# Gate spread as 32-row matmuls into shared PSUM banks, with the expert mix kept in SBUF

**Profiler page.** The page is one execution under the profiler, slowest core; times in us unless marked ns, Lnnn a source line. Parts: engine busy times, 40 slices in busy tenths (PEclk is TensorE's granted clock), DMA queues, the critical chain, the costliest instruction groups (busy, mean ns, idle before and its releaser), DMA issues.

```text
span 2889.4 us, 65724 instructions
## 1 busy us (share of the span) xinstructions
PE 2803.7 (97%) x14409; PEld 2063.7 (71%) x14409; DVE 2675.5 (93%) x6036; ACT 2633.6 (91%) x5003; POOL 2107.3 (73%) x1615
## 2 busy tenths in 40 slices
PE   5999999999999999999999999999999999999998
PEld 4777777777777777777777777777777777777775
DVE  5999999999999999999999999999999999999998
ACT  5999999999999999999999999999999999999997
POOL 4777777777777777777777777777777777777775
PEclk9999999999999999999999999999999999999999
DMA  3444444444444444444444444444444444444443
GB/s 110 156 149 151 146 146 146 150 151 152 149 146 148 152 150 151 146 146 152 150 152 147 146 146 146 146 146 146 146 152 150 153 147 146 149 151 151 149 146 109
DMA packets 179161, 423.87 MB, mean 147 GB/s; under 512 B 14212, under 2 KB 14600, under 8 KB 178952
## 3 DMA queue, kind: packets, MB, share of 16 engines
q1 hardware_dynamic: 178952, 422.11, 43.8%
HBM read 212.36 MB, written 209.72 MB: 146 GB/s over the span
## 4 chain that ended last, share of the span: by engine, by line
PE 87%; DVE 6%; issue 4%; ACT 2%; DVEq 1%; SPq 0%; POOLq 0%; DMA 0%; POOL 0%; ACTq 0%
PE ps_y L791 34%; PE ps_tok L791 17%; PE ps_out L791 17%; PE ps_gate L845 12%; PE ps_logits L816 3%; PE ps_logits L814 3%; DVE ps_gate L709 1%; DVE tok_lo L699 1%; DVE acc L709 1%; DVE acc L716 1%; ACT y L509 1%; DVE ps_gate L716 1%; ACT gate_parts L495 0%; DVE gate_parts L686 0%; DVEq L294 0%
## 5 line engine op out<-in xcount | busy, mean ns | idle before, releaser
L420 POOL TENSOR_TENSOR out_ring<-out_ring,x_ring 128x1024 f32<-128x1024 f32 x400 | 961.7, 2404 | 352.7 <-ACT out_ring L527 345.1
L509 ACT ACTIVATE y<-ps_y,shift 128x512 f32<-128x512 f32 x1600 | 1061.2, 694 | 0.7 <-PE ps_y L791 0.7
L412 POOL TENSOR_TENSOR x_lo<-x_ring,x_hi 128x1024 fp32r<-128x1024 f32 x400 | 963.9, 2410 | 11.2 <-ACT x_hi L454 11.2
L709 DVE TENSOR_TENSOR ps_gate<-y,ps_gate 128x512 f32<-128x512 f32 x1200 | 826.3, 689 | 60.1 <-PE ps_gate L845 54.7
L791 PE MATMUL ps_y<-tok_hi,wT_hi 128*128 128x512 f32 x1600 | 698.1, 436 | 0.4 <-ACT y L509 0.4
L845 PE MATMUL ps_gate<-gates_T,select 128*128 128x256 bf16 x3200 | 627.3, 278 | 47.2 <-DVE acc L709 43.5
L791 PE MATMUL ps_y<-tok_lo,wT_hi 128*128 128x512 f32 x1600 | 628.8, 393 | 0.0
L791 PE MATMUL ps_y<-tok_hi,wT_lo 128*128 128x512 f32 x1600 | 627.6, 392 | 0.0
L527 ACT ACTIVATE out_ring<-ps_out,shift 128x512 f32<-128x512 f32 x800 | 553.8, 692 | 5.6 <-PE ps_out L791 5.6
L716 DVE TENSOR_TENSOR acc<-ps_gate,acc 128x512 f32<-128x512 f32 x800 | 548.4, 685 | 0.1
L845 PEld LDWEIGHTS ps_gate<-gates_T,select 128*128 128x128 bf16 x3200 | 184.3, 98 | 487.1 <-issue 351.1
(11 more groups left out here) (75 smaller groups left out, 4245.9 us busy)
## 6 DMA issues: line engine op xcount, KB each, us to landing
x_ring<-in_x_dram SPq DMA_DIRECT2D x320, 640.0 KB, 5.1
out_dram<-out_ring SPq DMA_DIRECT2D x320, 640.0 KB, 3.4
ew_raw<-in_L_conv_ew_dram SPq DMA_DIRECT2D x1, 2304.0 KB, 10.6
w_raw<-in_L_conv_w_dram SPq DMA_DIRECT2D x2, 128.0 KB, 10.7
bn_v<-in_L_conv_bn_v_dram SPq DMA_DIRECT2D x1, 0.5 KB
bn_v<-in_L_conv_ebn_v_dram SPq DMA_DIRECT2D x1, 2.0 KB
bn_v<-in_L_conv_bn_v_dram SPq DMA_DIRECT2D x1, 1.0 KB
bn_g<-in_L_conv_bn_g_dram SPq DMA_DIRECT2D x1, 0.5 KB
```

Of the source, the lines that this page charges most:

```text
L412: nc.gpsimd.tensor_tensor(x_lo[:, o % 2], x_ring[:, :, place(o)], x_hi[:, o % 2].bitcast(F32), ALU.subtract).then_inc(x_lo_made, 1)
L420: nc.gpsimd.tensor_tensor(out_ring[:, :, place(o)], out_ring[:, :, place(o)], x_ring[:, :, place(o)], ALU.add).then_inc(res_added, 1)
L509: nc.scalar.activation(y[:, e], ps_y[:, e % 2], ACT.Silu, bias=shift[:, 1 + e:2 + e])\
L709: nc.vector.tensor_tensor(where, y[:, e], ps_gate[:, bank(o, e)], ALU.mult).then_inc(mix_step, 1)
```

**Starting point.**

| what | before |
|---|---|
| time, median of 3 | 2892.41 us |
| profiled execution, span | 2889.4 us |
| PE busy | 2803.7 us (97%) |
| DVE busy | 2675.5 us (93%) |
| ACT busy | 2633.6 us (91%) |
| POOL busy | 2107.3 us (73%) |
| chain that ended last | PE 87%, DVE 6%, issue 4%, ACT 2% |
| spread matmuls (L845) | 3200, 278 ns each |

**Task.**

```python
x_in = silu(bn1(einsum('bchw,oc->bohw', x, w1)))          # 256 -> 128 channels
tokens = x_in.transpose(0, 2, 3, 1).reshape(-1, 128)
logits = tokens @ router_w.T + router_b                    # E = 4
probs = softmax(logits)
topw, topi = top_k(probs, 2)
topw = topw / sum(topw)
wd = zeros((N, 4)).at[arange(N)[:, None], topi].set(topw)  # gates
ye = silu(ebn(einsum('nc,eoc->neo', tokens, ew[:, :, :, 1, 1])))
out_moe = einsum('neo,ne->no', ye, wd)
x_out = silu(bn3(einsum('bchw,oc->bohw', out_moe, w3)))    # 128 -> 256 channels
return x_out + x
```

**Change tried.** The gate tiles of experts 0 and 2 now lie in the first 256 columns of both PSUM banks, those of experts 1 and 3 in the last 256; each half of the chunk has its own bank. A spread matmul reads only the 32 rows of its quarter, so the two halves of an expert use different row groups of the TensorE array. One call spreads two experts (four matmuls), and there are two calls a chunk: the first waits for the last add of the chunk before, the second for `add` 1 of its own chunk. The mix goes to a new SBUF tile instead of PSUM, ScalarE reads it from there, and its low part is made on GpSimd. The orders of the lists of VectorE and TensorE change as shown.

```diff
--- before.py
+++ after.py
@@ -126,6 +126,7 @@
         tok_lo = sb("tok_lo", [P, TOK_SLOTS, CHUNK], F32R)
         y = sb("y", [P, E, CHUNK])
         acc = sb("acc", [P, E - 1, CHUNK])
+        mix = sb("mix", [P, 2, CHUNK])
         mix_hi = sb("mix_hi", [P, 2, CHUNK], F32R)
         mix_lo = sb("mix_lo", [P, 2, CHUNK], F32R)
 
@@ -266,10 +267,14 @@
 
             return pairs(i, o, len(SIDE_OPS), SIDE_AT[name])
 
-        def bank(o, e):
-
-
-            return 1 - o % 2 if e == 2 else o % 2
+        def gate_of(e):
+
+
+            return ps_gate[:, :, e % 2 * HALF:(e % 2 + 1) * HALF]
+
+        def halves(tile):
+
+            return tile.rearrange("p (h c) -> p h c", h=2)
 
         def rounds(i, o):
 
@@ -412,6 +417,13 @@
                     nc.gpsimd.tensor_tensor(x_lo[:, o % 2], x_ring[:, :, place(o)], x_hi[:, o % 2].bitcast(F32),
                                             ALU.subtract).then_inc(x_lo_made, 1)
 
+            def low_mix(i, o, n):
+
+                if exists(n):
+                    pool.wait_ge(mix_hi_made, count(i, o, 1, 1))
+                    nc.gpsimd.tensor_tensor(mix_lo[:, o % 2], mix[:, o % 2], mix_hi[:, o % 2].bitcast(F32),
+                                            ALU.subtract).then_inc(mix_lo_made, 1)
+
             def residual(i, o, n):
 
                 if exists(n):
@@ -434,6 +446,7 @@
 
                 side_gate(*at(2), 0)
                 side_gate(*at(2), 1)
+                low_mix(*at(-1))
                 residual(*at(-2))
                 split_x(*at(5))
 
@@ -516,7 +529,7 @@
                     if has_before(n, 2):
                         for j in range(CO):
                             act.wait_ge(out_done[j], count(i, o - 2, 1, 1))
-                    nc.scalar.activation(mix_hi[:, o % 2], ps_gate[:, bank(o, E - 1)], ACT.Copy).then_inc(mix_hi_made, 1)
+                    nc.scalar.activation(mix_hi[:, o % 2], mix[:, o % 2], ACT.Copy).then_inc(mix_hi_made, 1)
 
             def output_silu(i, o, n, j):
 
@@ -704,23 +717,18 @@
 
                 if exists(n):
                     dve.wait_ge(y_made, count(i, o, E, e + 1))
-                    dve.wait_ge(gate_spread, count(i, o, E, e + 1))
-                    where = acc[:, 0] if e == 0 else ps_gate[:, bank(o, e)]
-                    nc.vector.tensor_tensor(where, y[:, e], ps_gate[:, bank(o, e)], ALU.mult).then_inc(mix_step, 1)
+                    dve.wait_ge(gate_spread, count(i, o, E // 2, e // 2 + 1))
+                    where = halves(acc[:, 0]) if e == 0 else gate_of(e)
+                    nc.vector.tensor_tensor(where, halves(y[:, e]), gate_of(e), ALU.mult).then_inc(mix_step, 1)
 
             def add(i, o, n, e):
 
                 if exists(n):
                     dve.wait_ge(mix_step, count(i, o, MIX_STEPS, MIX_NEEDS[e]))
-                    where = acc[:, e] if e < E - 1 else ps_gate[:, bank(o, e)]
-                    nc.vector.tensor_tensor(where, ps_gate[:, bank(o, e)], acc[:, e - 1], ALU.add).then_inc(mix_step, 1)
-
-            def low_mix(i, o, n):
-
-                if exists(n):
-                    dve.wait_ge(mix_hi_made, count(i, o, 1, 1))
-                    nc.vector.tensor_tensor(mix_lo[:, o % 2], ps_gate[:, bank(o, E - 1)], mix_hi[:, o % 2].bitcast(F32),
-                                            ALU.subtract).then_inc(mix_lo_made, 1)
+                    if e == E - 1 and has_before(n, 2):
+                        dve.wait_ge(mix_lo_made, count(i, o - 2, 1, 1))
+                    where = acc[:, e] if e < E - 1 else mix[:, o % 2]
+                    nc.vector.tensor_tensor(halves(where), gate_of(e), halves(acc[:, e - 1]), ALU.add)                        .then_inc(mix_step, 1)
 
             def lead_in(i, o, n):
                 def at(by):
@@ -742,19 +750,18 @@
 
                 mul(*at(0), 0)
                 gate(*at(2), 0)
-                low_mix(*at(-1))
                 mul(*at(0), 1)
                 gate(*at(2), 1)
                 add(*at(0), 1)
+                gate(*at(2), 2)
+                gate(*at(2), 3)
                 mul(*at(0), 2)
-                gate(*at(2), 2)
+                gate(*at(2), 4)
                 add(*at(0), 2)
-                gate(*at(2), 3)
                 mul(*at(0), 3)
-                gate(*at(2), 4)
                 gate(*at(2), 5)
+                add(*at(0), 3)
                 low_tokens(*at(4))
-                add(*at(0), 3)
 
             run_steps(dve, step, lead_in)
 
@@ -826,25 +833,23 @@
                     product(ps_y[:, e % 2], KC + e, [tok_hi[:, o % TOK_SLOTS]], [tok_lo[:, o % TOK_SLOTS]])\
                         .then_inc(expert_done, 1)
 
-            def spread(i, o, n, e):
-
-                if exists(n):
-                    if e == 0:
+            def spread(i, o, n, two):
+
+
+                if exists(n):
+                    if two == 0:
                         pe.wait_ge(gate_step, made(i, o, "turned_gates"))
-
-
-                    if e == 0 and has_before(n, 1):
-                        pe.wait_ge(mix_step, count(i, o - 1, MIX_STEPS, MIX_ADD[2]))
-                    if e == 1:
-                        pe.wait_ge(mix_step, count(i, o, MIX_STEPS, MIX_MUL[0]))
-                    if e == 2 and has_before(n, 1):
-                        pe.wait_ge(mix_lo_made, count(i, o - 1, 1, 1))
-                    if e == 3:
+                        if has_before(n, 1):
+                            pe.wait_ge(mix_step, count(i, o - 1, MIX_STEPS, MIX_ADD[3]))
+                    else:
                         pe.wait_ge(mix_step, count(i, o, MIX_STEPS, MIX_ADD[1]))
-                    for part in range(2):
-                        last = nc.tensor.matmul(ps_gate[:, bank(o, e), part * HALF:(part + 1) * HALF],
-                                                select[:, (o % 2 * 2 + part) * E + e],
-                                                gates_T[:, o // 2 % PAIRS], start=True, stop=True)
+                    for e in (2 * two, 2 * two + 1):
+                        for part in range(2):
+                            q = o % 2 * 2 + part
+                            rows = slice(q * BLOCK, (q + 1) * BLOCK)
+                            last = nc.tensor.matmul(ps_gate[:, part, e % 2 * HALF:(e % 2 + 1) * HALF],
+                                                    select[rows, q * E + e], gates_T[rows, o // 2 % PAIRS],
+                                                    start=True, stop=True)
                     last.then_inc(gate_spread, 1)
 
             def output(i, o, n, j):
@@ -877,11 +882,9 @@
                 expert(*at(0), 2)
                 router(*at(3))
                 expert(*at(0), 3)
+                output(*at(-2), 1)
                 spread(*at(0), 1)
-                output(*at(-2), 1)
-                spread(*at(0), 2)
                 conv(*at(4))
-                spread(*at(0), 3)
 
             run_steps(pe, step, lead_in)
```

**After the run.** Slower: a run takes 24.5% more time than it did.

The changed kernel took 3602.06 us (median of 4 runs, 3599.25 to 3602.53) against 2892.47 us: the ratio is 1.245, 95% interval 1.243 to 1.247. The prediction had the side right and the time too low: 3370 us, in a range of 3120 to 3500 us.

What follows compares the result with a forecast made beforehand. The prediction took a new loop of waits from add 3 through the next first spread to bound the kernel, TensorE idling some 1.7 us a chunk: 400 x 8.2 = 3280, plus about 90, is 3370 us, range 3120 to 3500.

Steps and rivals of the forecast that it cites:

- a ring of waits: First spread waits for the previous chunk's add 3, following multiplies wait for that spread: about 8.2 us a chunk.
- the sum: Row durations added from one first spread to the next: 8.0 to 8.3 us for even, 8.1 to 8.5 for odd chunks.
- even chunks: Between first spreads: 3.9 us through add 1, second spread 0.3, convolution through signs 2.8, then 1.0; sum 8.0 to 8.3.
- The odd chunk: Between first spreads 8.1 to 8.5 us: 2.9 through output, 1.6 to 1.9 through high-gates copy, then 3.5 to 3.7.
- the loop turns: Start, end and 40 loop turns took 108 us before; about 90 us was added to the 400 chunks.
- the saving on TensorE: Spread halves on separate row groups and banks may run together, saving about 0.5 us a chunk.
- the way to the other side: Unseen slack lets TensorE keep pace and most spread saving: 6.5 us a chunk, 2700 us; faster by over 0.2%: chance 0.12.
- GpSimd's idle time: GpSimd takes the mix's low part, about 1.2 us, into idle time; VectorE loses 0.65 us.

**Why the prediction had the side right and the time too low.**

The prediction was 8.2 us a chunk for 400 chunks plus 90 us, 3370 us in all, and at most 3500. Measured were 3602 us, 710 more than before.

**The main cause of the 710 us is a ring of waits.** All gate tiles of a chunk share two PSUM banks after the change, so the first spread of a chunk waits for the last add of the chunk before, and the multiplies that lead to the next last add wait for that spread. TensorE used to pass through this place almost without waiting and set the pace with 6.96 us a chunk. When the kernel before got this single wait and nothing else, it took 3230 us, 338 us more: VectorE, which had been busy 6.7 of every 6.96 us, then stood 1.0 to 1.3 us in each chunk for spreads and logits that came later. In the changed kernel the ring takes 8.60 us for an even and 8.38 us for an odd chunk, on average 8.49, which is 1.53 us over 6.96 and 400 times that is 612 us of the 710. The prediction named this ring; that step was right. Why the wait itself can't simply be loosened, no run here shows. The Trainium skill ("PSUM — Partial Sum Buffer", section "PSUM bank collisions raise a hardware error") says that two engines must not be in the same bank and the same 32 partitions at once, even at other columns; by that, half of a shared bank can't be filled while VectorE works in the other half.

**The lists lengthen the ring in two places, and both were in the sum.** In even chunks the second spread of two experts waits for add 1; the convolution stands behind it, then token SiLU, high tokens, signs and second_logit, and only then the last add. With the convolution put ahead of that spread the even chunk fell from 8.60 to 7.71 us (the odd one from 8.38 to 7.95) and the kernel from 3602 to 3312 us. In odd chunks VectorE stands before mul 2 until ScalarE has copied the high gates, behind the last two SiLUs. With the gate operations at their old places the odd chunk fell from 8.38 to 7.32 us and the kernel to 3329 us. These two gains and the 338 us of the wait overlap, and can't be added up. A kernel with both undone was not run, so what the shared banks alone would cost in it stays open.

**What was mis-sized: even chunks.** The sum had 8.0 to 8.3 us and the trace has 8.60. The lines on which this rests, the first from the kernel before and the others from the kernel after:

```profile
1508.46 0.48 PE L791 MATMUL ps_tok<-x_hi,wT_hi 128*128 128x512 f32 x1
...
1803.48 0.45 DVE L650 STREAM_TRANSPOSE turned_logits<-ps_logits 128x256 f32<-128x256 f32 x1 [0.66 <-PE ps_logits L823]
...
1804.93 0.30 DVE L655 TENSOR_TENSOR ps_gating<-ps_gating,logits 128x128 f32<-128x128 f32 x1 [0.41 <-ACT ps_gating L489]
1805.14 0.68 DVE L731 TENSOR_TENSOR acc<-ps_gate,acc 128x512 f32<-128x512 f32 x1
...
1806.19 0.50 PE L798 MATMUL ps_tok<-x_hi,wT_hi 128*128 128x512 f32 x1
...
1809.08 0.19 ACT L495 ACTIVATE half_sign<-ps_gating 128x32 f32<-128x32 f32 x1
```

The way from the first spread to the end of add 1 took 4.13 us (1801.69 to 1805.82) instead of 3.9: VectorE idled 0.66 us for the router's logits and 0.41 us for their copy. From the second spread's wait to the convolution's first matmul it took 0.37 us instead of 0.3. And from that matmul to the end of the signs it was 3.08 us (1806.19 to 1809.27) instead of 2.8. The chain's row had been read for the start of the convolution, 1508.71, while its first matmul started at 1508.46 in the timeline of the kernel before; from there it had been 3.04 us all along. The last part, to the next first spread, was 1.02 us as predicted (1.0). The odd chunk, 8.38 us, lay in its range of 8.1 to 8.5 (its terms add up to 8.0 to 8.5), in part by luck, since its errors cancel: to the start of the output SiLU it took 3.16 us instead of 2.9, through the copy of the high gates 1.40 instead of 1.6 to 1.9, and from there to the next first spread 3.82 instead of 3.5 to 3.7. With 8.49 instead of 8.2 us for 400 chunks, 116 us were missing.

**What was mis-sized: the loop turns, by as much again.** The prediction gave 90 us to everything outside the steady chunks, less than the kernel before spends there (2892 less 400 times 6.96 is 108). It was 3602 less 400 times 8.49, that is 206 us. The loop turns 38 times, not 40 as the prediction has it, and between two turns ten chunks take 88.9 us on average where five steady pairs are 84.9. So a turn costs 4.0 us instead of the 1.4 of before (71.0 less 69.6). For 38 turns that is 99 us more, which with the 612 us of the ring makes the measured 710 to within 2 us. VectorE's timeline, kernel after, has a stop of 2.8 to 3.8 us at each turn, which was 1.6 to 2.0 us in the kernel before; one of them:

```profile
1856.19 0.69 DVE L722 TENSOR_TENSOR acc<-y,ps_gate 128x512 f32<-128x512 f32 x1 [3.03 <-issue]
```

and then TensorE, which had idled 3.44 us up to 1859.18, works at half clock from about 1860.8 on for some 3.5 us. The stretches of the kernel after are given by us, busy us of PE, PEld, DVE, ACT and POOL, granted clock (PEclk), DMA share, GB/s:

```profile
1861.10:1864.30 3.20, 3.20 (x9) 2.52 (x8) 1.97 (x4) 2.29 (x5) 3.20 (x2) 0.50 0.40 150
1865.00:1867.00 2.00, 2.00 (x14) 1.71 (x11) 1.84 (x5) 2.00 (x4) 0.00 (x0) 1.00 0.92 294
```

Half of the 2.4 GHz clock in the first stretch puts matmuls of 512 columns 0.43 us apart instead of 0.23. The Trainium skill ("TensorE: Matmul & The Clock Gate", "Part 1: The HAM clock gate") tells of such a gate that follows how busy the engine has been; the trace agrees, the granted clock being 0.50 behind this stop and 1.00 in the steady stretch of 1820 to 1837 us. The slow clock has its price: among the 37 stretches of ten chunks between turns, the one that ran at full clock took 87.7 us, the 31 with half clock for as long as here 88.8 us on average, and the 5 with half clock for twice as long 89.9 us. So of the 4.0 us of a turn somewhat over 1 us is clock (an estimate from these averages), and most of the rest is the stop.

The ring alone does not make a turn dear. With the single wait added to the kernel before, a turn cost 1.0 us (79.4 less 78.4 for ten chunks), the stop stayed at 1.6 to 2.0 us and the mean granted clock at 0.997. The longer stop goes with the new order of VectorE's list: with the gate operations put back to their old places in the changed kernel, and nothing else, it was 1.8 to 2.0 us and a turn cost 2.3 us. Why the order lengthens the stop, no run shows. The prediction carried the old cost over and missed both the longer stop and the clock.

**What the prediction had wrong without harm to the sum: the saving on TensorE.** It allowed 0.5 us a chunk for halves that run side by side. With the same waits and 128-row matmuls again the kernel took 3600.2 us, the same time. In the trace four 32-row spreads and the matmuls around them took 0.98 us against 0.91 for the 128-row form: the matmuls are 0.04 us quicker together, and the gaps at the change of form take that and more. The Trainium skill ("TensorEngine Tiling (Array Packing)", "Key Properties") says that changing the tiling mode drains the engine; the trace agrees in that the first 32-row matmul starts 0.32 us behind the matmul before it where a 128-row one starts 0.23 us behind, though it does not show what passes in between. So the way to the other side that the prediction gave, 6.5 us a chunk and 2700 us, finds no support in these traces: the spreads save nothing even where they wait for nothing.

**GpSimd: not the cause, though a third of the chain lies on it.** In the changed kernel it is GpSimd that waits, about 1.2 us in a steady pair of chunks, for VectorE's transposed logits, and with the low part of the mix back on VectorE the kernel got slower, 3741 us (in part because VectorE, on the ring, then has 0.65 us more to do). The profile's chain follows each instruction's predecessor on its engine and so runs through work that had slack. But the prediction's remark that this work fits into GpSimd's idle time was wrong too. In the kernel before, where TensorE sets the pace, moving the mix and its low part alone cost 130 us (3022.6 us); by the trace, GpSimd's list, taken in order, makes the logits of the next pair late.

**What to carry to other kernels.**

When a change merges buffers or waits, write down the ring that it closes, from the wait over every engine's list back to the same wait, and sum it by durations; compare that with the busiest engine's work, however idle the other engines look. In such a ring the order within each list costs time: an operation that waits for a third engine must not stand ahead of one that the ring needs. Ask also whether the engine that closes the ring has room to wait: one that is busy 93% of the time has none. Take the cost of a loop turn anew when the order of a list changes: here the stop at a turn grew from about 1.8 to 3.3 us on average, and the granted clock fell to half behind it.

**What the runs showed of the hardware.**

Changing between 128-row and 32-row matmuls is not free: with only four 256-column matmuls between two changes, the 32-row form took 0.07 us more in all than the plain one (0.98 against 0.91 us).

VectorE's stop at the loop turn depends on more than the loop: it was 1.6 to 2.0 us in the kernel before and 1.8 to 2.0 with the gate operations at their old places, but 2.8 to 3.8 us in the changed kernel and 2.7 to 3.8 in the one with only the convolution moved, whose lists on VectorE are alike. So it goes with the order of VectorE's list; by what mechanism was not tried.

TensorE's clock fell behind some of these stops and not behind others. With the gate operations at their old places, 7 of 37 stretches of ten chunks between turns ran at full clock and took 81.0 us on average, and the 29 with one short fall to half clock took 82.2 us, with VectorE's stops about the same (1.9 and 1.8 us). That puts one such fall at about 1.2 us, an estimate from these averages.
